# Boundaries of three stages: order of the first loads, place of the text store and of the empty rows' stores, place of the weights' split and of the tile plan

### Which function is being tuned?

```python
h = einsum('bnf,fd->bnd', patches(x), W)                  # 196 rows of 192 per image, f = 1452
h = concatenate([h, txt], axis=1)                         # 228 rows per image
h = h + attention(layernorm(h), Wqkv, Wproj, bproj)       # 12 heads; 4 groups of rows, each with the 8 first rows
# attention: softmax(q k^T / 4) v in each group; the 8 first rows are averaged over the groups
xf = layernorm(h)
scores = sigmoid(xf @ router_w.T)                         # 8 experts
idx = top_k(scores + balance_bias, 2)
tw = scores[idx] / (sum(scores[idx]) + 1e-20)
h = h + square(relu(xf @ w_fc_sh)) @ w_proj_sh + sum over the two experts of tw * square(relu(xf @ w1[e])) @ w2[e]
```

### What was edited?

In the embedding, the first half of the patch weights is loaded, then chunk 0, the second half, chunks 1 to 6, and only then the text and the zero rows; the weights' halves are split around chunk 0. The text rows' store goes from the end of SyncE's queue to GpSimd's, behind the text's layer norm (between chunks 13 and 14). In attention, the full waits for constants and small loads move to their first users, the split of the projection weights to behind the first image's normalisation, and the making of masks and tables behind that. The stores of the eight tiles behind all regions go from ScalarE's start to SyncE in steps 6 to 13; all empty rows are stored in one transfer of full rows instead of two, from a tile that GpSimd fills in steps 2 and 3. The tile plan, the same arithmetic, runs in the last image's `find_rows`, ahead of its positions.

```diff
@@ embedding, loads
             def load(k, i):
...
+                if isinstance(k, int) and k == i == 0:
+                    load_w(1)
+                if isinstance(k, int) and k == 0 and i == RING - 1:
+                    load_rest()
...
-            for n, half in enumerate(halves):
-                sp.dma_start(w[:, half, :], w_tok.rearrange("(t p) c -> p t c", p=kp)[:, half, :]).then_inc(w_in[n], 16)
...
+            def load_rest():
+                for gg in range(2):
+                    sp.dma_start(words[B * gg:B * gg + B, :, 0:CH], txt.rearrange("b (u g) c -> g b u c", g=2)[gg, :, :, :]).then_inc(words_in, 16)
+                sp.wait_ge(zpad_set, 1)
+                sp.dma_start(seq.rearrange("b (g r) c -> (b g) r c", g=2)[:, 126:128, :], zpad[:, :, :]).then_inc(rest_out, 16)
+            load_w(0)
             steps(sp, load)
             for i in range(RING - LAG, RING):
                 store(rounds - 1, i)
-            sp.wait_ge(row_ready, TXT_AT + 1)
-            for gg in range(2):
-                sp.dma_start(seq[:, 128 * gg + 126 - n_txt:128 * gg + 126, :], words[B * gg:B * gg + B, :, :]).then_inc(rest_out, 16)
...
@@ embedding, GpSimd
+            def text():
+                finish(TXT_AT + 1, words, *all_)
+                pool.wait_ge(row_ready, TXT_AT + 1)
+                for gg in range(2):
+                    pool.dma_start(seq[:, 128 * gg + 126 - n_txt:128 * gg + 126, :], words[B * gg:B * gg + B, :, :]).then_inc(words_out, 16)
+            steps(pool, chunk, text)
@@ attention, padding
             eng.wait_ge(plan, 1)
...
             to = slots[bass.ds(row, SLOTS), :].rearrange("(p i) c -> p i c", i=SLOTS // 128)
-            eng.dma_start(to[:, :, 0:CH], zrow[:, :, :]).then_inc(sent_, 16)
-            eng.dma_start(to[:, :, CH:ROW], nobody[:, n, :, :]).then_inc(sent_, 16)
+            eng.dma_start(to, empty[:, n, :, :]).then_inc(sent_, 16)
@@ attention, SyncE's step
+                if 6 <= s < 6 + E:
+                    sp.wait_ge(empty_set, 2)
+                    zero_rows(sp, E * REGION + (s - 6) * SLOTS, E + s - 6, pad_sent)
@@ attention, GpSimd's step
+                if s in (2, 3):
+                    half = slice(E * (s - 2), E * (s - 1))
+                    pool.memset(empty[:, half, :, 0:CH], 0.0)
+                    pool.memset(empty[:, half, :, CH + 1], -1.0)
+                    pool.iota(empty[:, half, :, CH], pattern=[[SLOTS, E], [1, SLOTS // 128]], base=2 * T + E * (s - 2) * SLOTS,
+                              channel_multiplier=SLOTS // 128, allow_small_or_imprecise_dtypes=True).then_inc(empty_set, 1)
@@ attention, ScalarE
-            act.wait_ge(consts, CONSTS)
-            act.wait_ge(heads_ready, 1)
-            act.wait_ge(const_in, CONST_IN)
-            act.activation(wa_high[:, :], wa[:, :], ACT.Copy).then_inc(w_high_done, 1)
...
-            for e in range(E):
-                zero_rows(act, E * REGION + e * SLOTS, E + e, tail_st)
+            def split_weights():
+                act.wait_ge(qkv_in, 48)
+                act.activation(wa_high[:, :], wa[:, :], ACT.Copy).then_inc(w_high_done, 1)
+                act.activation(wb_high[:, :], wb[:, :], ACT.Copy).then_inc(w_high_done, 1)
+                act.activation(wb_low[64:128, :], wb[64:128, :], ACT.Copy, scale=0.0).then_inc(w_split, 1)
...
                     last.then_inc(xn_ready, 1)
+                    if s == -2:
+                        split_weights()
@@ attention, VectorE
                     dve.tensor_tensor(xh[64:128, 256:512], px[0:64, 256:512], xh[0:64, 256:512], ALU.subtract)\
                        .then_inc(x_split, 1)
+                    if s == -2:
+                        make_tables()
...
                 dve.tensor_tensor(start[1 - i][:, :], start[i][:, :], total_v, ALU.add).then_inc(summed, 1)
+                if b == B - 1:
+                    make_plan()
                 dve.wait_ge(place, PLACE * b + 1)
```

More of the change, by code:

```diff
@@ L69, in embed_patches @@
         emb_out = [sem(f"emb_out{i}") for i in range(RING)]
-        zpad_set, rest_out, words_in, consts = sem("zpad_set"), sem("rest_out"), sem("words_in"), sem("consts_e")
+        zpad_set, rest_out, words_out, words_in, consts = sem("zpad_set"), sem("rest_out"), sem("words_out"), sem("words_in"), sem("consts_e")
         ln_stats, ln_mv, ln_var, ln_rstd, ln_mr, row_ready = (
@@ L114, in store, with load_w @@
                         sp.dma_start(by_group[gg, c + 2 * AUX - FIRST, :, :], emb[r][B * gg:B * gg + B, :]).then_inc(emb_out[r], 16)
[L116 to L121 removed]
+            def load_w(n):
+                sp.dma_start(w[:, halves[n], :], w_tok.rearrange("(t p) c -> p t c", p=kp)[:, halves[n], :]).then_inc(w_in[n], 16)
+            def load_rest():
[4 more added lines that the diff above has]
+            load_w(0)
             steps(sp, load)
@@ L124, in _ @@
                 store(rounds - 1, i)
-            sp.wait_ge(row_ready, TXT_AT + 1)
-            for gg in range(2):
-                sp.dma_start(seq[:, 128 * gg + 126 - n_txt:128 * gg + 126, :], words[B * gg:B * gg + B, :, :]).then_inc(rest_out, 16)
-            sp.wait_ge(rest_out, 48)
+            sp.wait_ge(rest_out, 16)
+            sp.wait_ge(words_out, 32)
             for i in range(RING):
@@ L172, in chunk, with split_w @@
                 dve.tensor_tensor(low[i][:, :, :], pat[i][:, :, :], high[i][:, :, :], ALU.subtract).then_inc(low_ready, 1)
+                if isinstance(k, int) and k == i == 0:
+                    split_w(1)
                 if not isinstance(k, int) or k * RING + i >= 2:
                     evacuate(k, i - 2)
+            def split_w(n):
+                dve.wait_ge(w_high, n + 1)
+                dve.tensor_tensor(w_parts[:, halves[n], 1, :], w[:, halves[n], :], w_parts[:, halves[n], 0, :], ALU.subtract).then_inc(w_ready, 1)
             dve.memset(zpad[:, :, :], 0.0).then_inc(zpad_set, 1)
-            for n, half in enumerate(halves):
-                dve.wait_ge(w_high, n + 1)
-                dve.tensor_tensor(w_parts[:, half, 1, :], w[:, half, :], w_parts[:, half, 0, :], ALU.subtract).then_inc(w_ready, 1)
+            split_w(0)
             def text():
@@ L210, in chunk @@
                     rows(k, i - 2)
-            steps(pool, chunk, lambda: finish(TXT_AT + 1, words, *all_))
+            def text():
[4 more added lines that the diff above has]
+            steps(pool, chunk, text)
             for i in (RING - 2, RING - 1):
@@ L220, in chunk, with round_w @@
                 act.activation(high[i][:, :, :], pat[i][:, :, :], ACT.Copy).then_inc(high_ready, 1)
-            for n, half in enumerate(halves):
+                if isinstance(k, int) and k == i == 0:
+                    round_w(1)
+            def round_w(n):
                 act.wait_ge(w_in[n], 16)
-                act.activation(w_parts[:, half, 0, :], w[:, half, :], ACT.Copy).then_inc(w_high, 1)
+                act.activation(w_parts[:, halves[n], 0, :], w[:, halves[n], :], ACT.Copy).then_inc(w_high, 1)
+            round_w(0)
             steps(act, chunk)
@@ L299, in attention_and_routing @@
         posi = [sb(f"posi{i}", [128, 2, J], I32) for i in range(2)]
-        zrow = sb("zrow", [128, SLOTS // 128, CH])
-        nobody = sb("nobody", [128, 2 * E, SLOTS // 128, 2])
+        empty = sb("empty", [128, 2 * E, SLOTS // 128, ROW])
         per_image = sb("per_image", [128, J])
@@ L323, in attention_and_routing @@
                 py[:, 1, 2 * R0 * AV:2 * PAIRS * AV].rearrange("p (s v) -> p s v", v=AV)]
-        zeroed, consts, const_in = sem("zeroed_a"), sem("consts_a"), sem("const_in")
+        zeroed, consts, const_in, qkv_in = sem("zeroed_a"), sem("consts_a"), sem("const_in"), sem("qkv_in")
         values_zeroed, ones_set = sem("values_zeroed"), sem("ones_set")
@@ L344, in attention_and_routing @@
         begun = sem("begun_a")
-        plan, pad_ready, pad_sent, tail_st = (sem(n) for n in ("plan", "pad_ready", "pad_sent", "tail_st"))
+        plan, pad_sent, empty_set = (sem(n) for n in ("plan", "pad_sent", "empty_set"))
         block = ctx.enter_context(nc.Block())
-        CONSTS = 23
-        CONST_IN = 16 * 10
+        CONSTS = 17
+        CONST_IN = 16 * 7
         ROUTE, PLACE = 7, 3
@@ L356, in pad @@
         def pad(eng, experts):
-            eng.wait_ge(pad_ready, 1)
+            eng.wait_ge(plan, 1)
             for e in experts:
@@ L404, in _ @@
             rest = w_qkv[C0:CH, :]
-            sp.dma_start(wa[:, :], w_qkv[0:C0, :]).then_inc(const_in, 16)
+            sp.dma_start(wa[:, :], w_qkv[0:C0, :]).then_inc(qkv_in, 16)
             for half in range(2):
-                sp.dma_start(wb[64 * half:64 * half + 64, :], rest).then_inc(const_in, 16)
+                sp.dma_start(wb[64 * half:64 * half + 64, :], rest).then_inc(qkv_in, 16)
             for b in range(1, 4):
@@ L420, in _ @@
             sp.wait_ge(pad_sent, 32 * E)
-            sp.wait_ge(tail_st, 32 * E)
             for i in range(2):
@@ L470, in _ @@
```

(80 more changed lines are left out.)

6 lines of the change are left out of this document (removed).

### What does the profiler show before the change?

How to read it: one execution, slowest core, us unless ns; L and a number is a source line. 1 busy time by engine, 2 the same in 40 slices (tenths; PEclk the granted TensorE clock), 3 DMA queues, 4 the chain that set the end, 5 groups by cost and what they waited for, 6 DMA issues and landing times. The chain is left out here.

```text
span 1825.0 us, 52175 instructions
## 1 busy us (share of the span) xinstructions
PE 1646.5 (90%) x17620; PEld 1535.2 (84%) x17620; DVE 1411.5 (77%) x4209; ACT 1024.1 (56%) x1941; POOL 976.0 (53%) x1287
## 2 busy tenths in 40 slices
PE   3899999928999999999999999639999999969998
PEld 3899999927888888888888888539999999958887
DVE  3788888834888888888888888647888888838888
ACT  2344434406777777777777777314554555525554
POOL 1588777731466566666666565625666666631110
PEclk9999999969999999999999999769999999979999
DMA  7777777640222222222222222267777777759996
GB/s 176 242 247 269 248 214 267 225 113 22 65 85 86 84 83 84 84 84 83 86 84 83 83 86 81 78 136 215 218 218 217 220 219 219 219 162 291 291 294 223
DMA packets 176781, 295.86 MB, mean 162 GB/s; under 512 B 44269, under 2 KB 127642, under 8 KB 176492
## 3 DMA queue, kind: packets, MB, share of 16 engines
q1 hardware_dynamic: 137580, 219.47, 41.4%
q0 software_dynamic: 27040, 60.66, 10.2%
q10 hardware_dynamic: 12000, 13.59, 2.2%
HBM read 194.46 MB, written 99.16 MB: 161 GB/s over the span
## 5 line engine op out<-in xcount | busy, mean ns | idle before, releaser
L140 PE MATMUL emb_ps<-w_tok_parts,pat_high 121*128 121x384 f32 x1176 | 339.1, 362 | 37.2 <-DVE pat_low L172 37.1
L978 POOL DMA_INDIRECT y_rows_dram<-y_x,dest_i x244 | 234.3, 960 | 177.6 <-DVE y_x L1049 136.8
L503 POOL DMA_INDIRECT slots_dram<-x,posi x256 | 255.0, 996 | 130.8 <-issue 130.8
L142 PE MATMUL emb_ps<-w_tok_parts,pat_low 121*128 121x192 f32 x1176 | 295.9, 252 | 0.0
L220 ACT ACTIVATE pat_high<-pat 121x1536 fp32r<-121x1536 f32 x98 | 145.9, 1489 | 200.0 <-DMA pat<-patches 196.8
L140 PEld LDWEIGHTS emb_ps<-w_tok_parts,pat_high 121*128 121x128 f32 x1176 | 222.7, 189 | 38.5 <-issue 34.7
L142 PEld LDWEIGHTS emb_ps<-w_tok_parts,pat_low 121*128 121x128 f32 x1176 | 226.6, 193 | 0.0
L172 DVE TENSOR_TENSOR pat_low<-pat,pat_high 121x1536 fp32r<-121x1536 f32 x98 | 172.3, 1758 | 30.7 <-ACT pat_high L220 27.8
L197 POOL TENSOR_TENSOR vare_one<-mv_one,eps 128x1 f32<-128x1 f32 x98 | 127.6, 1302 | 96.7 <-DVE mv_one L166 96.7
L1038 PE MATMUL yp_x<-w_x,hT_x 96*128 96x192 f32 x976 | 178.8, 326 | 0.1
L1080 ACT ACTIVATE xT_high_x<-tp_x 96x512 fp32r<-96x512 f32 x122 | 72.5, 594 | 173.6 <-PE tp_x L1019 173.6
(11 more groups left out here) (221 smaller groups left out, 4606.2 us busy)
## 6 DMA issues: line engine op xcount, KB each, us to landing
pat<-patches SPq DMA_DIRECT2D x98, 726.0 KB
w_x<-w_experts SPq DMA_DIRECT2D x122, 288.0 KB
x_x<-slots_dram SPq DMA_DIRECT2D x122, 194.0 KB, 2.6
y_c<-y_rows_dram SPq DMA_DIRECT2D x38, 576.0 KB, 6.6
h_sb<-seq_dram SPq DMA_DIRECT2D x64, 194.0 KB, 2.5
x_c<-x_dram POOLq DMA_DIRECT2D x38, 288.0 KB, 6.1
hs_c<-h_dram SPq DMA_DIRECT2D x38, 288.0 KB, 4.3
out_dram<-hs_c ACTq DMA_DIRECT2D x38, 288.0 KB, 4.1
```

The lines of the kernel that those rows point to most:

```text
L140: pe.matmul(ps[i][:, :, :].rearrange("p a c -> p (a c)"), high[i][:, t, :], w_parts[:, t, :, :].rearrange("p a c -> p (a c)"), start=(t == ...
L142: last = pe.matmul(ps[i][:, 0, :], low[i][:, t, :], w_parts[:, t, 0, :], start=False, stop=(t == kt - 1))
L503: pool.indirect_dma_start(slots, bass.IndirectOffsetOnAxis(ap=posi[i % 2][:, n, t:t + 1], axis=0), x2[i][:, t, 0:ROW], None).then_inc(sent ...
L978: pool.indirect_dma_start(y_rows, bass.IndirectOffsetOnAxis(ap=dest_i[c % R][:, n:n + 1], axis=0), y[c % R][:, n, :], None).then_inc(y_st[ ...
```

### How fast was the old version?

| | |
|---|---|
| three runs | 1828.41, 1833.09, 1833.55 us (median 1833.09) |
| the profiled execution | 1826.66 us, span 1825.0 us |
| busy: TensorE, VectorE, ScalarE, GpSimd | 90%, 77%, 56%, 53% |
| embedding, 0 to about 380 us | first patch matmul at 29.24, last at 376.60 |
| of it 60 to 100 us | TensorE busy 32.0 of 40 us, DMA share 0.74 to 0.77 |
| of it 100 to 340 us | TensorE busy 240 of 240 us |
| attention, 390 to about 1205 us | in 415 to 1170: TensorE busy 716 of 755 us, DMA share 0.28 |
| routed experts, from 1210 us | first slots loaded at 1210.63 |
| the queue's wait for the text stores at the end of embedding | 7.5 us |
| wait for the empty rows' stores at the end of attention | 6.6 us |

### What was predicted before the run?

Three joints between stages were each taken as bounded by something else, with the work inside the stages unchanged. Gains of 16 + 4 + 5 + 3 less 3 made 25 us, giving 1808 us, range 1797 to 1818.

### Did it help?

Run time went down by 1.1%.

| | before | after |
|---|---|---|
| median of four runs each | 1833.32 us (1828.41 to 1840.83) | 1811.62 us (1808.82 to 1817.20) |
| profiled execution, its span | 1826.66 us, 1825.0 us | 1810.58 us, 1809.0 us |

The ratio is 0.9889 with a 95% interval of 0.9857 to 0.9920: the medians differ by 21.7 us, the ratio makes it 20.3 us, and its interval on the median of before allows 15 to 26 us.

The account below looks back on a forecast made before the run.

Parts of the forecast that it names:

- sum of 25 us: Whole kernel: work inside the stages stays, so the gain is the joints' sum, 16 + 4 + 5 + 3 - 3 us.
- attention's start: Start of attention: without the stores and with the split behind the normalisation, first projection near 398.5 instead of 414.6; 16 us.
- embedding's end: Barrier after embedding: waited 7.5 us for the text stores; without them the last patch rows still must land; 4 us.
- attention's end: End of attention: a plan before the last positions, with half the stores, leaves the scatter last; 5 us.
- embedding's start: Start of embedding: first matmul moves from 29.2 to about 14 us, but patch loads set the pace; 3 us.
- the text store in the middle: Embedding: the text store, 1.5 MB in the middle of a tight stretch, costs back some 3 us.
- delay the last positions by its 8 us: End of attention: the 8 us plan delays the last positions to 1191.4, still ahead of their scatter.
- The filling of the empty rows by GpSimd: Attention's first images: with GpSimd's text store, stalls TensorE by over 25 us together, about 1840 us; chance of slower 0.02.

### Why was the prediction right, and in which steps it was wrong?

The kernel went from 1833.32 to 1811.62 us (ratio 0.9889, 0.9857 to 0.9920). The forecast was 1808 us, from a sum of 25 us: 16 at attention's start, 4 at embedding's end, 5 at attention's end, 3 at embedding's start, less 3 for the text store in the middle. The range held, and the largest term and its mechanism were right; the rest of the sum came near partly by luck, as its errors have different signs.

**The main cause is attention's start.** The forecast was 16 us, because ScalarE first waited for every small load and constant and then issued sixteen stores before its first normalisation. Between the stage's first load and its first projection there were 24.53 us before and 8.74 us after: 15.8 us. Moving the sixteen stores alone, in the kernel before, brought this to 15.51 us and the time to 1823.55 us, ratio 0.9961 (0.9938 to 0.9985). Putting only the waits and the early split back into the changed kernel brought it to 15.28 us and the time to 1819.58 us (0.9919, 0.9895 to 0.9943). So the stores are 9.0 us and the waits 6.5 us; they stood one behind the other on ScalarE, and each could be taken away by itself. Nothing waited for these stores before the stage's end; what they held was the engine's own queue. The Trainium skill says in DMA: Bandwidth & Descriptors, section Rules for kernel authors, that many small transfers should be made one large one, since small ones are mostly overhead; the trace agrees, as issuing the 2 KB half of an empty tile took ScalarE 0.55 to 0.64 us, like the 192 KB half with 0.65 to 0.68 us.

**Embedding's end was forecast too small.** The step was that patch rows would still have to land for most of the wait, leaving 4 us. From the last chunk's sum to attention's first load it was 13.21 to 13.27 us in five profiles with the text store last, and 5.65 to 5.66 us in three with the store in the middle: 7.6 us. In the kernel before a patch row's store took 5.5 us to land in the median over the stage, which would fit the forecast; but in the changed kernel, at the stage's end, the queue waited only 1.2 us for one.

**Attention's end was near in size and wrong in cause.** The step named the plan made before the last positions, together with half the stores. The gap from the last scatter's start to the first tile's load went from 14.25 to 8.62 us, 5.6 us; against a second profile with the old end, where it was 11.53 us, it is 2.9 us. With the old embedding and the plan back behind the last positions it stayed at 8.64 us, and the time at 1812.37 us (0.9895) against 1814.86 (0.9912) with the plan early. The eight transfers that are left there are issued before the last scatter in either order. The plan's place is worth nothing measurable. What the shorter gap rests on is the single transfer per empty tile; that it is this alone was not tried by itself. The step also let the early plan delay the last positions by its 8 us. It hardly did: before, VectorE had waited 4.2 us at that place for an earlier scatter to land, and the plan now fills this time. The last image's first scatter started 2.25 us after the scatter ahead of it, against 2.02 us before.

**Embedding's start was forecast at 3 us, and nothing of it came.** The step counted 3 us of the 15 us head start of the first matmul. Its reason was right: the loads, not TensorE, set the pace, and the text has to pass the queue before chunk 7 in either order. But then nothing need be left, and something is paid. With the text put back ahead of the chunks, TensorE began at 29.57 us instead of 14.59, and the kernel took 1809.48 us (0.9895, 0.9864 to 0.9926) against 1811.62 (0.9889). With the text stored last, too, the two load orders gave 1814.86 us (text first, 0.9912) and 1814.35 us (0.9914). In the changed kernel the chunk before the text was rounded at 45.25 us and the next at 57.44 us; TensorE worked for 0.24 us in 52 to 56 and not at all in 56 to 60. The granted clock was 0.80 and then 0.50 there, the lower of its two levels, 1.2 GHz, and still 0.50 in 60 to 64, when the matmuls began again. In all three profiles with the new order the mean clock in 20 to 60 us was 0.84 or 0.85, and in all five with the old order 1.00. The Trainium skill says in TensorE: Matmul & The Clock Gate, section HAM oscillation — how this bites in real kernels, that waits for DMA between short bursts of matmuls send TensorE back to the low clock; this trace agrees with the numbers above.

Whether the new order costs more than its head start stays open. The last chunk's sum stood at 385.65 us in the mean of the three profiles with the new order (381.50 to 389.57) and at 380.67 us in the mean of the five with the old (376.89 to 385.07). That is 5 us, with overlapping spreads, and the timed ratios, 0.0002 worse and 0.0006 better, do not confirm it. What makes the same embedding code vary by 8 us was not tried either. In the profile of before the first chunks came 3.4 to 4.3 us apart, in another run of the same code 4.5 us.

**The text store in the middle was forecast at 3 us and cost about 1.** TensorE was busy 38.57 to 39.67 of the 40 us from 100 to 140 in the three profiles that have it there, and 40.00 in the five that do not.

**The filling of the empty rows by GpSimd, feared as a stall, cost nothing where it runs.** From the first image's keys to the sixth's it was 52.05 us before (417.17 to 469.22) and 52.10 us after (402.82 to 454.92), with both fills of 2.7 us in between.

**The sum took the gains at the joints between stages as the gain of the whole.** They are, as measured, 15.8 + 7.6 + 5.6 us, less about 1 for the store in the middle: 28 us; the timed difference is 21.7 us. Attention's two joints gave 21.4 us, but the whole stage, from its first load to the first tile's load, took 820.53 us before and 806.18 us after: 14.4 us. Of the 7 us that are missing, 4.0 lie between the last image's normalisation and its last scatter (58.02 us before, 62.02 after). There the work runs out and the clock falls, and in the changed kernel's profile it fell sooner: 0.94 in 16 to 20 us behind that normalisation and 0.50 from 20 us on, while before it was 1.00 up to 28 us. In four other profiles, three of them with the same attention code as the changed kernel, it stayed at 1.00 that long and the stretch took 58.15 to 58.28 us; in the one with the plan moved behind the last positions it fell to 0.62 in 20 to 24 us, and the stretch took 60.87 us. That the clock is the cause is read from these traces and was not tried by itself, nor why it falls sooner in some. The other 3.0 us lie between the sixth and the last normalisation (676.38 and 679.42 us) and stay open as well.

Over the four profiles with the changed stage whole the stage took 804.2 us in the mean, 16.3 us less than before. That agrees with the times: with the old embedding the changed stage gave 1814.86 us (0.9912, 0.9879 to 0.9944), so by the ratios some four fifths of the gain, 16 of 20 us, are attention's. The embedding as a whole is the rest, some 4 us, inside the intervals.

### What carries over to other kernels?

At a stage's boundary, look at what the first engine's queue does ahead of its first useful instruction. A store that nothing waits for costs its issue time there (0.65 us each, sixteen in a row 9 us), and one wait for all constants lasts as long as the slowest of them. Starting the first matmul sooner was worth nothing here, where loads set the pace, and a large transfer set between the chunks opened a gap which was then paid again at the lower clock. Before a few us are read from two traces, measure how far the same code varies: here interval by interval, 0.1 us at the barriers and 8 us in the load-bound stretch. And after the joints are read, read the whole stage: here two joints gave 21.4 us and the stage 14.4 to 18.3.

### What did the runs show of the hardware that was not expected?

- Issuing the same two text loads took SyncE's queue 4.54 us ahead of the chunks and 27.44 us behind the first seven; together with the zero rows they kept chunk 7 unissued until 45.09 us, although its buffer was free at 14.4 us (the end of chunk 0's split). Here the time of an issue depended on what was queued in front of it.
- The barrier between embedding and attention repeats to 0.06 us over runs and chips (13.21 to 13.27), while the embedding before it, with the same instructions, ended between 376.89 and 385.07 us.
- The gap at attention's end was 14.25 us with sixteen transfers for padding that SyncE ended issuing at 1198.45 us, behind the last scatter, and 8.6 us once they were fewer and done before it. When the padding came last it added its landing, 6.6 us of waiting in one profile and 4.8 in another; when the scatter came last, about 7.7 us passed from the end of its issue to the next stage's first load (1190.06 to 1197.72).
- Where attention runs out of work, the granted clock was 0.50 from 20 us behind the last normalisation in the changed kernel's profile, and 1.00 up to 28 us in three others with the same attention code. The stretch to the last scatter took 62.02 us in the first and 58.18 to 58.28 us in the others.
